# One batch loop rescheduled: scores ahead of top-k, a second value bank, context work moved to the turn before

## The chip, the cores and the metric

The kernel runs on one core of a Trainium2 chip. The metric is device time in microseconds from start to end of one execution. The engines are TensorE (PE, with its weight loads as PEld), VectorE (DVE), ScalarE (ACT), GpSimd (POOL) and SyncE (SP), which here only issues DMAs. Each runs its own instruction stream in order, and they meet through semaphores.

## The reference

Two layers on `x` of 8 batches x 512 tokens x 512 features, with a context of 120 keys for each batch. The change is in layer 0:

```python
x = x + tanh(g_xattn[0]) * L0_xattn(layernorm(x), ctx, ctx, ...)   # 16 heads of 32; top 12 of 120 keys
x = x + tanh(g_ffn[0])   * L0_ffn(layernorm(x), w1, b1, w2, b2)    # 512 -> 2048 -> 512, gelu; own weights per batch

# L0_xattn
q, k, v = split_heads(query @ Wq.T + bq), split_heads(key @ Wk.T + bk), split_heads(value @ Wv.T + bv)
rel = einsum('bhqd,bhkd->bhqk', q, k) * scale
threshold = top_k(rel, 12)[0][..., -1:]
attn = softmax(where(rel < threshold, -inf, rel))
out = einsum('bhqk,bhkd->bhqd', attn, v) @ Wo.T + bo
```

Layer 1 (another attention and another MLP) follows on all batches and is the same in both kernels.

## The kernel before

**Arithmetic.** Each float32 operand of a product is split into a high and a low float16 part. `product` issues three matmuls for high x high, low x high and high x low. ScalarE makes the high part (`_hi`, `x_high`, `q_high`, `w1_high`, `hidden_high`), VectorE the low part by a subtraction (`_lo`, `x_low` and so on).

**Turns.** Layer 0 is a software pipeline over the batches. A turn does the attention of batch `b` and the MLP of batch `c = b - 1`. `turns` calls turn 0 with attention alone, then a hardware loop of seven turns with both, then a turn with an MLP alone. Layer 1 starts after a barrier at the end of layer 0.

**Stations.** Inside a turn each engine's stream is written as a list of numbered stations, `k` = 0 to 40. Before the change `FIRST` = `REAR` = 15. At each station an engine issues, in a fixed order, what falls due:

- Stations 0 to 15: one up-projection (`mlp(k)`, `bM` from `xtb` and `w1x`). Stations 0 to 2 also have the context: transposes of `cx` into `bT[0]`, keys (`bS` from `cxt` and `wk`; VectorE adds the bias into `rep`, ScalarE copies it into four places of `kb`, VectorE makes the low half) and values (`bY`, then `v`). Stations 2 to 5 transpose the normalised tokens, 6 to 9 project queries.
- An attention step `s` (0 to 15) is one of four token tiles `t` with one of four groups of four heads. Station 15 + s: scores into `bS` (L442), ScalarE's copy to `sc` (L369), VectorE's top-k (two `MAX8` rounds with `MATCH_REPLACE8` between, L702 to L709). Station 16 + s: ScalarE's exponential (L379), VectorE's mask (L719). Station 17 + s: transposes of the masked weights into `bP` (L511), ScalarE's copy to `pt` (L387). Station 18 + s: values into `bO` (L521).
- For each tile `t`, counted in `r = k - REAR`: normalise (`cx <- bO`, L691) at `r = 7 + 4t`, output transposes (L532) at `8 + 4t`, output projection into `bY` at `9 + 4t`, residual and layernorm statistics (L732, L623) at `10 + 4t`, normalised tile `xn` (L633) at `11 + 4t`, its transposes (L457) at `12 + 4t`, its halves `xtb` at `13 + 4t`.
- `DOWN_AT` lists at which stations the sixteen down-projection pieces stand, each 4 x 3 matmuls of 512 columns. VectorE adds a finished tile to `xb` (`output`, L751), and ScalarE issues the store.

**Order inside a station.** On PE: up-projection, token transposes, queries, scores (L442), transposes of step i (waits for its mask), values, output transposes, output projection, then down pieces. On ACT: splits of weights and hidden tile, score copy, exponential, `pt` copy, and so on. On DVE: splits, normalise, top-k, mask, output split, residual, next tile. An engine that waits holds up all that stands behind in its stream.

**Buffers.** There is one value bank `bO`: the first value matmul of tile `t` waits for tile `t - 1`'s normalisation (`o_norm`). `ao` is the same memory as `cx`, three score buffers `sc` (`NSC`), three hidden buffers `hp`. SP issues for each turn the bias, the context `cx` and the tokens `xin` (both when the last residual is done), then the weight rows.

Of the kernel before, what the change touches and what calls it, by code (L numbers as in the profile page):

```python
# [7 lines left out]
ALU = mybir.AluOpType  # L8
# [6 lines left out]
P = 128  # L15
B = 8
S = 512
# [75 lines left out]
def layer0(nc, io):  # L93
# [6 lines left out]
    with ExitStack() as ctx:  # L100
# [39 lines left out]
        cx = sb("cx", [P, D])  # L140
        cxt = [sb(f"cxt{h}", [P, NK, KEYS], F16) for h in "hl"]
# [13 lines left out]
        ao = cx  # L155
# [7 lines left out]
        hp = [sb(f"hp{i}", [P, S]) for i in range(3)]  # L163
# [6 lines left out]
        bQ = [bS, bY]  # L170
        bM = [pb("bM0"), pb("bM1")]
# [44 lines left out]
        def turns(eng, turn):  # L216

            turn(0, None)
            with eng.Fori(0, B - 1) as c:
                turn(c + 1, c)  # L220
            turn(None, B - 1)

        @block.sync
        def _(sp):
# [5 lines left out]
            def turn(b, c):  # L230
# [12 lines left out]
                if b is not None:  # L243
                    hold(res1, b, 0)
                    sp.dma_start(cx[0:KEYS, :], io["ctx_1024"][b]).then_inc(ld_c, 16)
                    sp.dma_start(xin[:], x_v[b]).then_inc(ld_x, 16)
                if c is not None:
# [24 lines left out]
        def _(pool):  # L272
# [23 lines left out]
            def turn(b, c):  # L296
# [11 lines left out]
        def _(act):  # L308
# [11 lines left out]
            def turn(b, c):  # L320
                def x_high(n):
                    wait(act, xt_ps, b, n + 1)
                    t, u = n % NT, (1 + n if n < NT else 1)
# [15 lines left out]
                def hidden_high(c, m):  # L339
# [4 lines left out]
                    if m >= 3:  # L344
                        wait(act, h_lo, c, m - 2)
                    nc.scalar.activation(hp[m % 3][:], bM[m % 2][:], ACT.Gelu_apprx_tanh, bias=b1[:, m:m + 1], scale=1 / WS)
# [3 lines left out]
                def attention(k):  # L350
                    s, r = k - FIRST, k - REAR
                    if k == 0:
                        wait(act, cxt_ps, b, 1)
                        nc.scalar.activation(cxt[0][:], four(bT[0][:, 0:NK * KEYS]), ACT.Copy).then_inc(cx_hi.sem, 1)
                    if k == 1:
                        wait(act, k_full, b, 1)
# [3 lines left out]
                        ins.then_inc(k_hi.sem, 1)  # L360
                    if 2 <= k < 2 + NT:
                        x_high(k - 2)
# [31 lines left out]
                    if r % 4 == 1 and 0 <= (r - 13) // 4 < NT:  # L394
                        x_high(NT + (r - 13) // 4)
# [1423 lines left out]
```

## Time and profile before

| | us |
|---|---|
| Median of 3 runs (lowest, highest) | 3313.79 (3300.41, 3314.52) |
| The profiled execution | 3313.26 |
| Its span, first to last instruction | 3311.4 |
| TensorE matmuls busy | 2711.2 (82%) |
| VectorE busy | 1962.9 (59%) |
| ScalarE busy | 1333.0 (40%) |
| Mean granted TensorE clock | 0.906 |

How to read it: a timeline row is start, duration, engine, line, operation, output and inputs, shapes, count, and in brackets the idle time of that engine before it with what ended it. Matmuls overlap, so the price of one in a row of many is the distance between starts. The granted clock is 1.00 at 2.4 GHz and 0.50 at 1.2 GHz; a stretch's mean lies between.

### The profile page before, as it was taken

To read this page: it belongs to the slowest core of one execution; us is meant where nothing else is said; L and a number is where in the kernel's file an instruction comes from. 1 tells how busy PE (TensorE), PEld (TensorE's weight loads), DVE (VectorE), ACT (ScalarE), POOL (GpSimd) and SP (SyncE) were. 2 spreads that over 40 slices of the span, in tenths; PEclk is the share of its full clock that TensorE was granted. 3 is DMA by queue.
4 is the path that set the end of the run, shared out by engine and by line. 5 is a ranking of instruction groups with operands and counts; after the bars stand their busy time and mean duration, and the time that the engine had idled before them with its cause. 6 is when DMAs were issued, how large, how long until landed. Compare 5 with 4: busy or idle time off the path is not lost. (4 is left out here: it accounts for less than half of the span.)

```text
span 3311.4 us, 47624 instructions
## 1 busy us (share of the span) xinstructions
PE 2711.2 (82%) x15456; PEld 1505.6 (45%) x15456; DVE 1962.9 (59%) x5750; ACT 1333.0 (40%) x2643; POOL 380.7 (11%) x468
## 2 busy tenths in 40 slices
PE   3788888888888788889348888988879898887988
PEld 2544444453544444454125445463544546444463
DVE  4768575766857576674246555474655647465472
ACT  3454353635435363644253333333323334332332
POOL 1000000000000000000003021130312213031120
PEclk8698898989898898989659999999999999989999
DMA  2030211203031130303410000000000000000000
GB/s 73 1 118 14 92 53 58 87 10 122 14 100 45 59 86 32 104 10 121 151 55 1 16 14 17 13 1 17 13 17 13 17 1 13 17 13 17 13 1 13
DMA packets 66959, 135.03 MB, mean 41 GB/s; under 512 B 8137, under 2 KB 9161, under 8 KB 64688
## 3 DMA queue, kind: packets, MB, share of 16 engines
q1 hardware_dynamic: 62032, 123.23, 11.7%
q10 hardware_dynamic: 4224, 8.39, 0.7%
q8 instruction: 152, 2.49, 0.3%
q0 software_dynamic: 480, 0.34, 0.1%
q14 instruction: 71, 0.58, 0.1%
HBM read 106.77 MB, written 16.78 MB: 37 GB/s over the span
## 5 line engine op out<-in xcount | busy, mean ns | idle before, releaser
L441 PE MATMUL bM<-w2xl,hxh 128*128 128x512 f16 x512 | 217.1, 424 | 0.0
L440 PE MATMUL bM<-w2xh,hxh 128*128 128x512 f16 x512 | 216.8, 423 | 0.0
L442 PE MATMUL bM<-w2xh,hxl 128*128 128x512 f16 x512 | 215.5, 421 | 0.0
L299 POOL TENSOR_TENSOR rstd<-vare,half 128x1 f32<-128x1 f32 x64 | 42.5, 664 | 1454.7 <-DVE vare L627 1454.7
L369 ACT ACTIVATE sc<-bS 128x480 f32<-128x480 f32 x128 | 73.0, 570 | 299.1 <-PE bS L442 294.8
L521 PE MATMUL bO<-v,pt 120*128 120x32 f32 x1024 | 148.1, 292 | 47.8 <-DVE cx L691 47.8
L1271 ACT ACTIVATE l_qkth<-l_bT 128x512 f16<-128x512 f32 x128 | 76.5, 598 | 274.9 <-PE l_bT L1466 274.9
L521 PEld LDWEIGHTS bO<-v,pt 120*128 120x128 f32 x1024 | 147.2, 221 | 54.4 <-ACT pt L387 22.2
L702 DVE MAX8 top<-sc 128x8 f32<-128x120 f32 x512 | 107.2, 274 | 101.0 <-ACT sc L369 100.7
L1194 POOL TENSOR_TENSOR l_ex<-l_sc,l_smax 128x480 f32<-128x480 f32 x128 | 126.4, 987 | 334.4 <-DVE l_smax L1736 333.5
L379 ACT ACTIVATE ex<-sc,nb 128x120 f32<-128x120 f32 x512 | 160.4, 384 | 4.0
L511 PE MATMUL bP<-ident,ex 128*120 128x128 f32 x512 | 89.6, 302 | 69.1 <-DVE ex L719 68.9
L719 DVE SCALAR_TENSOR_TENSOR ex<-sc,top,ex 128x120 f32<-128x120 f32 x512 | 143.7, 339 | 0.0
L706 DVE MATCH_REPLACE8 rep<-top,sc 128x120 f32<-128x120 f32 x512 | 131.2, 270 | 2.1 <-issue 2.1
L1676 DVE TENSOR_TENSOR l_qktl<-l_bT,l_qkth 128x512 f16<-128x512 f32 x128 | 88.0, 687 | 68.9 <-ACT l_qkth L1271 68.8
L1466 PE MATMUL l_bT<-l_ident,l_qk 128*128 128x128 f32 x512 | 84.0, 289 | 49.2 <-POOL l_qk L1168 34.1
L1323 PE MATMUL l_bW<-l_owh,l_aoth 128*128 128x512 f16 x256 | 98.4, 384 | 31.2 <-DVE l_xr L1755 31.2
L440 PE MATMUL bM<-xtbh,w1x0h 128*128 128x512 f16 x192 | 78.3, 408 | 55.3 <-issue 51.6
L746 DVE TENSOR_TENSOR hxl<-hp,hxh 128x512 f16<-128x512 f32 x128 | 88.4, 691 | 58.0 <-ACT hxh L347 58.0
L1659 DVE CAST l_hx1h<-l_rl 128x512 f16<-128x512 f32 x64 | 27.3, 427 | 158.9 <-ACT l_rl L1256 158.8
L1669 DVE TENSOR_TENSOR l_rm<-l_bU,l_trig 128x512 f32<-128x512 f32 x128 | 82.2, 684 | 63.0 <-PE l_bU L1456 61.7
L1659 DVE CAST l_hx0h<-l_rl 128x512 f16<-128x512 f32 x64 | 34.2, 534 | 139.0 <-ACT l_rl L1256 139.0
(412 smaller groups left out, 7643.9 us busy)
## 6 DMA issues: line engine op xcount, KB each, us to landing
w1r<-w SPq DMA_DIRECT2D x128, 256.0 KB, 2.7
w2r<-w SPq DMA_DIRECT2D x128, 256.0 KB, 2.6
xin<-x SPq DMA_DIRECT2D x8, 1024.0 KB, 5.8
xb<-xr SPq DMA_DIRECT2D x8, 1024.0 KB, 4.7
mid<-xb ACTq DMA_DIRECT2D x8, 1024.0 KB, 4.9
l_xin<-mid SPq DMA_DIRECT2D x8, 1024.0 KB, 6.0
out<-l_xo SPq DMA_DIRECT2D x8, 1024.0 KB, 4.2
l_xo<-L_ffn_w_fc SPq DMA_DIRECT2D x2, 1024.0 KB, 6.5
```

What stands on the lines that cost most here:

```text
L379: ins = nc.scalar.activation(ex[i % 2][:, j, :], sc[i % NSC][:, j, :], ACT.Exp, bias=nb[:, i % 2, j:j + 1], scale=EXP0)
L440: mm(out, lhs(0), rhs(0), start=(k == 0), stop=False)
L441: mm(out, lhs(0), rhs(1), start=False, stop=False)
L442: return mm(out, lhs(1), rhs(0), start=False, stop=(k == n - 1))
L511: ins = nc.tensor.transpose(bP[0:KEYS, j * P:(j + 1) * P], ex[i % 2][:, j, :], ident[:])
L521: ins = mm(bO[:, col:col + HD0], pt[i % 2][0:KEYS, j, :], v[0:KEYS, col:col + HD0], start=True, stop=True)
L702: ins = vec.max(top1[s % NSC][:, j, :], sc[s % NSC][:, j, :])
L706: ins = vec.match_replace(rep[:, j, :], top1[s % NSC][:, j, :], sc[s % NSC][:, j, :], LOWEST)
L719: ins = vec.scalar_tensor_tensor(ex[i % 2][:, j, :], sc[i % NSC][:, j, :], top2[i % NSC][:, j, TOP - 9:TOP - 8], ex[i % 2][:, j, :], ALU.i ...
L746: vec.tensor_tensor(hx[1][:, m, :], hp[m % 3][:], hx[0][:, m, :], ALU.subtract).then_inc(h_lo.sem, 1)
L1194: nc.gpsimd.tensor_tensor(ex[s % 3][:], sc[s % 2][:], smax[:, s % 2, :].unsqueeze(2).to_broadcast([P, HG, KEYS]), ALU.subtract)\
L1323: mm(out, lhs(0), rhs(0), start=(k == 0), stop=False)
```

## The change

All of it is in layer 0; what is computed stays the same.

- **Scores earlier.** `LAG` 1 becomes 3, so scores and their copies stand at station 13 + s. Top-k starts at station 14 + s (`TOPK_AT`); exponential, mask, transposes and values stay where they were. Five score buffers instead of three.
- **Two value banks.** `bV = [bO, bT[1]]`, by `t % 2`. The value matmuls of tile `t` wait for the normalisation of tile `t - 2`. `ao` gets memory of its own; the late token transposes all use `bT[0]`.
- **Context a turn earlier.** The context work of the next batch (`nxt`) stands at `r` = 18 (transposes), 20 (keys) and 23 (values) of the turn before, in the bank `bP`; that of batch 0 stands ahead of turn 0. The context load for the next batch is issued behind the token load.
- **Later stations.** The transposes of the second layernorm move from `12 + 4t` to `14 + 4t`, their halves from `13 + 4t` to `15 + 4t`; a turn has 43 stations. Down pieces: twelve between `r` = 1 and 15, then `r` = 18, 22, 24 and 25.
- **Loop.** Six rounds instead of seven; the seventh turn, which has no next batch, is written out behind the loop.
- Two hidden buffers instead of three.

```diff
-LAG = 1
+AO_T, WO_AT, RES_AT, NORM_AT, XT_AT, XLOW_AT = 8, 9, 10, 11, 14, 15
+CX_AT, K_AT, V_AT = 18, 20, 23
+LAG = 3
 FIRST = NM - LAG
+TOPK_AT = FIRST + 1
 REAR = NM - 1
-STATIONS = REAR + STEPS + 10
-DOWN_AT = [REAR + n for n in (1, 2, 3, 4, 5, 6, 8, 10, 11, 12, 14, 15, 16, 18, 19, 20)]
+STATIONS = REAR + STEPS + XLOW_AT - 3
+DOWN_AT = [REAR + n for n in (1, 2, 3, 4, 6, 7, 8, 10, 11, 12, 14, 15, 18, 22, 24, 25)]
-NSC = 3
+NSC = 5
...
+        ao = sb("ao", [P, D])
-        ao = cx
-        hp = [sb(f"hp{i}", [P, S]) for i in range(3)]
+        hp = [sb(f"hp{i}", [P, S]) for i in range(2)]
+        bV = [bO, bT[1]]
...
-            turn(0, None)
-            with eng.Fori(0, B - 1) as c:
-                turn(c + 1, c)
-            turn(None, B - 1)
+            turn(0, None, 1)
+            with eng.Fori(0, B - 2) as c:
+                turn(c + 1, c, c + 2)
+            turn(B - 1, B - 2, None)
+            turn(None, B - 1, None)
...
+                if nxt is not None:
+                    hold(cxt_ps, b, 1)
+                    sp.dma_start(cx[0:KEYS, :], io["ctx_1024"][nxt]).then_inc(ld_c, 16)
...
+                def context(d, n):
+                    if n == CX_AT:
+                        pe.wait_ge(ld_c, d * 16 + 16)
+                        wait(pe, pt_copy, d, 0)
...
+                    if n == K_AT:
+                        wait(pe, cx_lo, d, 1)
+                        wait(pe, s_copy, d, 0)
...
-                        if g == 0 and t:
-                            wait(pe, o_norm, b, t)
+                        if g == 0 and t >= 2:
+                            wait(pe, o_norm, b, t - 1)
...
-                            ins = mm(bO[:, col:col + HD0], pt[i % 2][0:KEYS, j, :], v[0:KEYS, col:col + HD0],
+                            ins = mm(bV[t % 2][:, col:col + HD0], pt[i % 2][0:KEYS, j, :], v[0:KEYS, col:col + HD0],
...
+                if c is None:
+                    for n in (CX_AT, K_AT, V_AT):
+                        context(b, n)
                 for k in range(STATIONS):
...
                     if b is not None:
                         attention(k)
+                    if nxt is not None:
+                        context(nxt, k - REAR)
```

## Rows read from the trace of the kernel before

**Rows 1.** Stretches of the span: each engine's busy time, TensorE's granted clock, DMA.

```profile
core 0: us, PE busy (x) PEld busy (x) DVE busy (x) ACT busy (x) POOL busy (x), PEclk, DMA share, GB/s
827.10:910.20 83.10, 73.59 (x374) 42.11 (x375) 67.45 (x370) 37.03 (x104) 1.10 (x2) 0.86 0.04 14
...
22.00:179.90 157.90, 103.49 (x454) 67.94 (x455) 99.45 (x455) 56.38 (x137) 4.88 (x8) 0.71 0.08 26
```

**Rows 2.** TensorE's timeline at turn borders: last token transposes, first up-projection.

```profile
start us, us, engine line op out<-in xcount [idle before <-releaser]
179.89 0.61 PE L440 MATMUL bM<-xtbh,w1x0h 128*128 128x512 f16 x1 [1.49 <-DVE xtbl L640]
...
753.22 0.58 PE L440 MATMUL bM<-xtbh,w1x0h 128*128 128x512 f16 x1 [8.33 <-issue]
...
934.87 1.12 PE L457 MATMUL bT<-ident,xn 128*128 128x128 f32 x4 [3.26 <-DVE xn L633]
944.55 0.59 PE L440 MATMUL bM<-xtbh,w1x0h 128*128 128x512 f16 x1 [8.57 <-issue]
...
1508.34 1.11 PE L457 MATMUL bT<-ident,xn 128*128 128x128 f32 x4 [3.25 <-DVE xn L633]
1511.62 0.58 PE L440 MATMUL bM<-xtbh,w1x0h 128*128 128x512 f16 x1 [2.16 <-DVE xb L751]
```

**Rows 3.** TensorE's timeline in the front of one turn: keys, a wait, first scores.

```profile
760.34 0.22 PE L440 MATMUL bS<-cxth,wkh 128*128 128x120 f16 x1
...
762.81 0.22 PE L442 MATMUL bS<-cxth,wkl 128*128 128x120 f16 x1
...
773.75 0.66 PE L457 MATMUL bT<-ident,xn 128*128 128x128 f32 x4 [2.31 <-DVE xn L633]
...
817.70 0.37 PE L440 MATMUL bS<-kbh,qth 128*128 128x480 f16 x1
```

**Rows 4.** VectorE's timeline: a split, one top-k round, one mask; the last mask.

```profile
826.94 0.69 DVE L766 SCALAR_TENSOR_TENSOR w2xl<-w2r,w2xh 128x512 f16<-128x512 f32 x1
827.54 0.84 DVE L702 MAX8 top<-sc 128x8 f32<-128x120 f32 x4
...
830.45 0.33 DVE L719 SCALAR_TENSOR_TENSOR ex<-sc,top,ex 128x120 f32<-128x120 f32 x1
...
831.49 0.69 DVE L766 SCALAR_TENSOR_TENSOR w2xl<-w2r,w2xh 128x512 f16<-128x512 f32 x1
...
909.80 0.35 DVE L719 SCALAR_TENSOR_TENSOR ex<-sc,top,ex 128x120 f32<-128x120 f32 x1
```

**Rows 5.** Waits grouped by waiter and releaser, 827.1 to 910.2.

```profile
engine line waited for: us in total, times, longest us
...
DVE top L702 <- ACT sc L369: 11.8, 7, 5.2
...
PE bP L511 <- DVE ex L719: 7.2, 6, 4.0
PE bO L521 <- DVE cx L691: 6.2, 3, 3.0
```

**Rows 6.** TensorE's timeline: one station of the middle; one matmul of a slow piece.

```profile
897.34 0.65 PE L511 MATMUL bP<-ident,ex 128*120 128x128 f32 x4 [0.20 <-DVE ex L719]
897.82 0.98 PE L521 MATMUL bO<-v,pt 120*128 120x32 f32 x8
898.64 0.38 PE L440 MATMUL bM<-w2xh,hxh 128*128 128x512 f16 x1
898.86 0.38 PE L441 MATMUL bM<-w2xl,hxh 128*128 128x512 f16 x1
...
901.23 0.37 PE L440 MATMUL bS<-kbh,qth 128*128 128x480 f16 x1
901.43 0.37 PE L441 MATMUL bS<-kbl,qth 128*128 128x480 f16 x1
...
907.37 0.63 PE L440 MATMUL bM<-w2xh,hxh 128*128 128x512 f16 x1
```

**Rows 7.** VectorE's timeline in the end of the turn: the last residual.

```profile
931.65 0.75 DVE L732 SCALAR_TENSOR_TENSOR xr<-bY,gs,xin 128x512 f32<-128x512 f32 x1 [3.47 <-PE bY L541]
```

**Rows 8.** ScalarE's timeline: score copy, then the exponentials of an earlier step.

```profile
832.65 0.57 ACT L369 ACTIVATE sc<-bS 128x480 f32<-128x480 f32 x1 [3.77 <-PE bS L442]
...
833.36 1.25 ACT L379 ACTIVATE ex<-sc,nb 128x120 f32<-128x120 f32 x4
```

More of the change, by code:

```diff
@@ L343, in hidden_high @@
                         wait(act, b2_lo, c, 0)
-                    if m >= 3:
-                        wait(act, h_lo, c, m - 2)
-                    nc.scalar.activation(hp[m % 3][:], bM[m % 2][:], ACT.Gelu_apprx_tanh, bias=b1[:, m:m + 1], scale=1 / WS)
+                    if m >= 2:
+                        wait(act, h_lo, c, m - 1)
+                    nc.scalar.activation(hp[m % 2][:], bM[m % 2][:], ACT.Gelu_apprx_tanh, bias=b1[:, m:m + 1], scale=1 / WS)
                     nc.scalar.activation(hx[0][:, m, :], bM[m % 2][:], ACT.Gelu_apprx_tanh, bias=b1[:, m:m + 1], scale=1 / WS)\
                         .then_inc(h_read.sem, 1)
[L350 to L356, printed above, removed]
+                def context(d, n):
+                    if n == CX_AT:
+                        wait(act, cxt_ps, d, 1)
+                        nc.scalar.activation(cxt[0][:], four(bP[:, 0:NK * KEYS]), ACT.Copy).then_inc(cx_hi.sem, 1)
+                    if n == K_AT:
+                        wait(act, k_full, d, 1)
                         for j in range(HG):
@@ L360, in attention @@
                         ins.then_inc(k_hi.sem, 1)
+                def attention(k):
+                    s, r = k - FIRST, k - REAR
                     if 2 <= k < 2 + NT:
@@ L464, in queries @@
                     elif g == 1:
-                        wait(pe, v_done, b, 1)
+                        wait(pe, res1, b, 0)
                     else:
@@ L509, in attention @@
                             wait(pe, pt_copy, b, i)
+                        else:
+                            wait(pe, v_done, b, 1)
                         for j in range(HG):
@@ L572, in mlp @@
                             mm(bM[t % 2][:], upper[:], b2w[:], start=False, stop=True).then_inc(z_ps.sem, 1)
+                if c is None:
+                    for n in (CX_AT, K_AT, V_AT):
+                        context(b, n)
                 for k in range(STATIONS):
@@ L578, in turn @@
                         attention(k)
+                    if nxt is not None:
+                        context(nxt, k - REAR)
                     if c is not None and k >= NM:
@@ L608, in _, with turn @@
             dve.wait_ge(s_setup, 1)
-            def turn(b, c):
+            def turn(b, c, nxt):
                 chain.n = 0
@@ L668, in attention @@
                         ins.then_inc(k_lo.sem, 1)
-                        wait(dve, v_ps, b, 1)
-                        vec.tensor_scalar(v[0:KEYS, :], bY[0:KEYS, :], 1 / WS, None, ALU.mult).then_inc(v_done.sem, 1)
+                        wait(dve, v_ps, d, 1)
+                        vec.tensor_scalar(v[0:KEYS, :], bP[0:KEYS, :], 1 / WS, None, ALU.mult).then_inc(v_done.sem, 1)
+                def attention(k):
+                    r = k - REAR
+                    if k == 0:
+                        dve.wait_ge(ld_x, b * 16 + 16)
                     if k < NT:
@@ L769, in mlp @@
                         output({NM + 7: 0, NM + 8: 1, NM + 15: 2}[k])
+                if c is None:
+                    for n in (CX_AT, K_AT, V_AT):
+                        context(b, n)
                 for k in range(STATIONS):
@@ L778, in turn @@
                         attention(k)
+                    if nxt is not None:
+                        context(nxt, k - REAR)
                     if c is not None and k >= NM:
```

115 lines of the change are left out of this document (58 added, 57 removed).

## The prediction

> **What bounds the kernel now.** I read the clock and the stretches first, then TensorE's order of instructions over one turn, then the grouped waits, then VectorE's order. Layer 0 is eight batches. Turn 0 does the attention of batch 0 alone, seven turns do the attention of one batch with the MLP of the batch before, and a last one does an MLP alone. The seven run from the first up-projection at 179.89 to the one at 1511.62, so 1331.7 us; a loop turn lasts 944.55 - 753.22 = 191.3 us [rows 2]. Layer 1 begins after that and is not touched. The profiled execution took 3313.3 us with a span of 3311.4; the median of the runs shown is 3313.8, so sums made on the trace carry over.
>
> I cut a turn into three. The **front** goes from the first up-projection to the end of the first mask (826.9, where the next VectorE instruction starts [rows 4]): 73.7 us. The **middle** goes to the end of the last mask (909.80 + 0.3): 83.2 us. The **end** goes to the next turn's first up-projection: 34.4 us. The front is TensorE's: it has the next piece of work at hand nearly always. The middle is a duel. VectorE waits 11.8 us in 7 waits for a copied score tile, and TensorE waits 7.2 us in 6 waits for masks and 6.2 us in 3 waits for the normalised output that frees the single value bank [rows 5]. In this stretch the granted clock is 0.86, so 0.28 x 83 = 23 us of it went by at 1.2 GHz [rows 1]; a matmul of 512 columns then takes 0.63 where it takes 0.38 [rows 6]. The end is a chain: last output projection, residual (931.65), statistics, last transpose (934.87), and then 9.7 us until the next matmul, 8.57 of them idle with nothing to wait for [rows 2, 7]. At the exit of the loop the same place takes 1511.62 - 1508.34 = 3.3 us [rows 2]. So jumping back costs TensorE some 6.4 us.
>
> **The change, part by part.**
>
> *Front.* The first score matmul starts at 817.70, 64.5 us into the turn [rows 3]. Ahead of it TensorE loses the key projection (760.34 to 762.86, 2.5 us), the value projection (13 matmuls of 512 columns at 0.22, 2.8 us), the context transposes (as four probability transposes, 897.34 to 897.82, 0.5 us) and two up-projections, since scores stand two stations earlier (12 matmuls each, 2.6 us, the price of a down piece, 898.64 to 901.23) [rows 3, 6]. The wait of 2.3 us for a normalised tile at 773.75 [rows 3] came while VectorE split keys and values; with that gone the first tile's statistics run before the first up-projection has ended, so I drop it. 64.5 - 2.5 - 2.8 - 0.5 - 5.2 - 2.3 = 51.2 us. From there VectorE must do three top-k rounds instead of two before the first mask (2.9 each, 827.54 to 830.45), the mask (1.0), six weight and hidden splits of 0.6 (826.94 to 827.54) that now come in between [rows 4], and wait first for score, copy and one weight copy, some 2.3: 8.7 + 1.0 + 3.6 + 2.3 = 15.6. New front: 66.8 us, 6.9 less. TensorE has by then done the first down piece and waits some 5 us for that mask, as it waits 4.0 at worst now [rows 5]; a low clock follows it.
>
> *Middle.* VectorE's own work is 83.2 - 11.8 = 71.4 us, less the one top-k round that went to the front: 68.5. Three edits work on the waits. Scores two stations ahead (with five score buffers for three) mean that top-k finds its tile ready. Two value banks mean that the first value matmul of a token tile no longer waits for the normalisation. Of the 16 down pieces 12 stay here, on all but three of stations 16 to 30, with the stations of output projections kept free. Is TensorE fast enough? A station with a piece is score 0.6 (three matmuls at 0.20), transposes 0.48, values 0.82 and piece 2.6: 4.5 us [rows 6]. VectorE's is 2.9 + 1.0 = 3.9, with a split 4.5, with residual and statistics over 6 [rows 4]. TensorE's sum for the middle is 11 pieces (28.6), 13 scores (7.8), 15 transposes (7.2), 13 value rounds (10.7), two output projections (5.6) and three tile transposes (1.4): 61.3 us. So VectorE sets the middle, if the exponentials come in time. ScalarE is a queue, and the exponential of step i stands behind the copy of score i + 3, as it stood behind that of i + 1. Copy to end of exponential is 832.65 to 834.61, 2.0 us [rows 8]. From one mask to the mask two later the path is transposes, values, piece, score, copy and exponential, mask: 0.5 + 0.8 + 2.6 + 0.6 + 2.0 + 1.0 = 7.5, and handovers; VectorE's own two stations are 7.8 to 9.1. It fits at 2.4 GHz, by about a microsecond. At 1.2 GHz the piece alone takes 2.6 us more and it doesn't fit, so each stretch of low clock behind a TensorE wait passes one to three microseconds on. I count three such waits (before the first mask; at the station without a piece; where residual, statistics and an output meet). The bounds are 0 and 11.8 us, all of today's waits; I take 2.5, nearer to 0, because the waits of 5.2 us and the next largest stand behind value-bank waits that the change takes away. New middle: 71.0 us.
>
> *End.* Counted from the last mask: values and the third output projection end at 4.5, the last value round at 5.4, the context transposes at 6.3; VectorE's residual, statistics, last normalisation and split reach 9.7; output transpose to 10.4; keys (2.5) to 13.0; last output projection (2.8) to 15.8; then without a wait a tile transpose 0.5, a piece 2.6, values 2.8 and two pieces with bias of 2.8: 27.3. The last tile is normalised 3.2 us after the projection, at 19.0 (931.65 to 934.87 [rows 2, 7]), and waits for TensorE, not the other way round. With the 9.7 us of the jump, which starts when the last transpose is sent: 37.0, so 2.6 more than now. The same by subtraction: 34.4, plus 5.8 of context work, less the 3.2 us that TensorE waits there now. Four pieces stand in this stretch before and after. ScalarE's key copies and VectorE's key split come with it; both engines are idle then, and if that cover were gone they would cost up to 5 us. The context load is issued behind the input load by SP; its semaphore was met a turn ago, so nothing queues behind it.
>
> A turn is then 66.8 + 71.0 + 37.0 = 174.8 us. The loop has six rounds instead of seven, with the seventh turn written out. Five turns with the jump: 874.0. One without: 168.4. The written-out one has no context work and no jump: its end is 22.1 + 3.3 = 25.4, in all 163.2. Sum 1205.6, against 1331.7: 126 us gained. One jump fewer is 6.4 of this.
>
> On that jump the trace and the Trainium skill differ. "Advanced Engine Details and Errata", section Control Flow Timing, gives about 108 ns for a compare-and-branch. By that figure the dropped jump would be worth nothing and the time 6 us higher; the rows at the two places decide.
>
> *Turn 0* (157.9 us at a mean clock of 0.71 [rows 1]): the context goes ahead of everything, where its waits were covered by statistics (+3); its end takes the next context, the keys ahead of the last projection (+3); the middle may win back up to its own score waits, which the same causes make, say 5. I take 0, bounds -5 and +6.
>
> Sum: 3313.3 - 126 = **3187 us**.
>
> **Rivals.** *The exponentials keep the engines tied.* If ScalarE's order decides, the mask still waits for a score that TensorE sends late, and all 11.8 us come back: 9.3 x 7 = 65 more, 3252 us. For it: the one microsecond of room. Against: two of the three waits in TensorE's order are gone. *The clock stays low, and the kernel is slower.* TensorE is left with 61.3 us of work in a middle of 71, so it stops briefly at nearly each mask. If that keeps it at 1.2 GHz throughout, the middle is 122 us and the time 3187 + 7 x 51 = 3544. It decides from a middle of 89 us (18 us a turn is all the gain), which needs 28 of the 61 us done at half speed, some 56 us of the stretch. The rows show 23 us now, with more waits than will be left. "TensorE: Matmul & The Clock Gate", section A second HAM failure mode: psum-queue depth-cycling, says that frequent short stops between groups of matmuls make the clock swing; by that rule the time is this rival's, and the trace so far agrees only in part. *The start stays as it is*: if the wait at 773.75 has another cause, it costs 2.3 x 7 = 16 us: 3203.
>
> **How the numbers follow.** Forecast: 0.66, of which 0.10 is the third rival, inside its spread. Middle 0 to 6 over its work, turn 0 by its bounds: 3165 to 3234. Exponentials (3252): 0.20. Low clock: 0.06. Something unpriced that takes most of the gain (3260 to 3330): 0.06. Better than all bounds: 0.02. The range 3150 to 3260 takes in the first two. A measurement here can tell about 0.5%, 16.6 us, from no change. Faster 0.91, the same 0.03, slower 0.06.
>
> **What would show it.** A turn of about 175 us between first up-projections; the first score 51 us into it; grouped waits of top-k for scores near zero; no value matmul waiting for the normalised tile; TensorE without a gap from the last mask to the last transpose, and then the jump's idle time as before; a granted clock in the middle above 0.86. I am wrong if masks wait for exponentials by microseconds, if the clock there is below 0.8, or if the jump grows.

## The result and the profile after

| | before | after |
|---|---|---|
| Median of the runs, us | 3314.2 | 3144.0 |
| Lowest, highest | 3300.4, 3316.6 | 3141.1, 3146.9 |
| The profiled execution, its span | 3313.3, 3311.4 | 3146.2, 3144.4 |
| Mean granted TensorE clock | 0.906 | 0.923 |

The ratio after to before is 0.9495, 95% interval 0.9467 to 0.9523: 5% faster. The time lies 43 us below the forecast of 3187 and 6 us below the lower end of the range.

The same three stretches of a turn in the kernel after, front, middle and end, and then turn 0 (columns as in [rows 1]):

```profile
core 0: us, PE busy (x) PEld busy (x) DVE busy (x) ACT busy (x) POOL busy (x), PEclk, DMA share, GB/s
680.30:745.50 65.20, 60.28 (x283) 27.38 (x283) 47.06 (x124) 46.57 (x85) 3.17 (x4) 0.99 0.44 142
745.50:817.20 71.70, 68.21 (x374) 41.91 (x374) 64.44 (x355) 36.23 (x103) 1.10 (x2) 0.89 0.06 16
817.20:847.50 30.30, 27.36 (x186) 16.87 (x185) 15.33 (x29) 7.33 (x13) 1.10 (x2) 1.00 0.17 54
22.00:175.60 153.60, 102.34 (x518) 69.35 (x518) 103.12 (x462) 59.06 (x142) 4.88 (x8) 0.74 0.09 28
```

and the two later stretches of the kernel before, of which the last was not among the rows:

```profile
753.20:826.90 73.70, 66.39 (x342) 31.95 (x341) 48.77 (x112) 48.04 (x87) 3.18 (x4) 0.98 0.35 108
910.20:944.50 34.30, 22.53 (x128) 13.16 (x126) 11.39 (x21) 5.11 (x9) 1.10 (x2) 0.84 0.25 86
```

The middle fell from 83.1 to 71.7 us, with a clock of 0.89 for 0.86, and in it VectorE's busy time is 64.4 of 71.7. The end carries 58 matmul rows more (the context work) and is still 4 us shorter: TensorE, busy 22.5 of 34.3 us there, is now busy 27.4 of 30.3, at a clock of 1.00. That last line is the one the forecast did not see coming.

TensorE's timeline of the changed kernel, where [rows 2 and 3] stand for the kernel before: the first score, the wait for the first mask, and three turn borders (inside the loop, at its exit, and behind the written-out turn):

```profile
start us, us, engine line op out<-in xcount [idle before <-releaser]
680.28 0.39 PE L458 MATMUL bM<-xtbh,w1x0h 128*128 128x512 f16 x1 [2.07 <-DVE xb L783]
...
729.67 0.37 PE L458 MATMUL bS<-kbh,qth 128*128 128x480 f16 x1
...
745.63 1.11 PE L537 MATMUL bP<-ident,ex 128*120 128x128 f32 x4 [4.15 <-DVE ex L751]
764.22 1.11 PE L537 MATMUL bP<-ident,ex 128*120 128x128 f32 x4 [1.56 <-DVE ex L751]
797.49 0.65 PE L537 MATMUL bP<-ident,ex 128*120 128x128 f32 x4 [1.80 <-DVE ex L751]
...
844.66 0.38 PE L597 MATMUL bM<-b2w,upper 128*128 128x512 f16 x1
844.87 0.60 PE L478 MATMUL bT<-ident,xn 128*128 128x128 f32 x4
847.55 0.39 PE L458 MATMUL bM<-xtbh,w1x0h 128*128 128x512 f16 x1 [2.07 <-DVE xb L783]
...
1179.38 0.60 PE L478 MATMUL bT<-ident,xn 128*128 128x128 f32 x4
1182.15 0.38 PE L458 MATMUL bM<-xtbh,w1x0h 128*128 128x512 f16 x1 [2.16 <-DVE xb L783]
...
1341.09 0.60 PE L478 MATMUL bT<-ident,xn 128*128 128x128 f32 x4
1343.85 0.38 PE L458 MATMUL bM<-xtbh,w1x0h 128*128 128x512 f16 x1 [2.16 <-DVE xb L783]
```

A loop turn is 847.55 - 680.28 = 167.3 us for 191.3. The first score stands 49.4 us into it, for 64.5. From the last transposes to the next up-projection it takes 2.7 us whether the loop jumps back (844.87) or not (1179.38); before, it took 9.7 and 3.3. The idle time that nothing released, 8.57 us [rows 2], is gone, and what is left waits for VectorE's write of `xb`.

TensorE's and VectorE's waits in the middle, grouped (waiter, releaser, us, times, longest), of which [rows 5] are the counterpart:

```profile
PE bP L537 <- DVE ex L751: 7.5, 3, 4.1
DVE ex L751 <- ACT ex L392: 3.6, 4, 2.3
...
DVE top L741 <- DVE rep L738: 0.5, 1, 0.5
```

Top-k no longer waits for scores (11.8 us before), no value matmul waits for the normalised tile (6.2 us before), and the masks wait 3.6 us for exponentials.

### The profile page after: what moved, and what is told of

Its sections match the earlier page's. It is cut to its first block, busy times and chain, and to the rows that moved or that the text cites. A ratio compares the mean times of both kernels' runs of the same rounds, so it can differ in the third digit from the quotient of the medians.

```text
span 3144.4 us, 47366 instructions
## 1 busy us (share of the span) xinstructions
PE 2664.8 (85%) x15456; PEld 1498.9 (48%) x15456; DVE 1956.2 (62%) x5750; ACT 1332.0 (42%) x2643; POOL 380.0 (12%) x468
## 4 chain that ended last, share of the span: by engine, by line
PE 22%; issue 17%; POOL 5%; DVE 4%; ACT 2%; POOLq 0%; DMA 0%; DVEq 0%
PE l_bS L1455 1%; PE l_bS L1456 1%; PE l_bW L1456 1%; PE l_bW L1455 1%; POOL l_qk L1204 1%; POOL l_qk L1205 1%; PE l_bT L1380 1%; POOL l_xo L1221 1%; POOL l_ex L1231 1%; DVE l_stat L1612 1%; PE l_bW L1360 1%; PE l_bW L1361 1%; PE l_bW L1362 1%; PE l_bO L1562 1%; PE l_bU L1471 1%
## 5 line engine op out<-in xcount | busy, mean ns | idle before, releaser
L459 PE MATMUL bM<-w2xl,hxh 128*128 128x512 f16 x512 | 208.6, 407 | 0.0
L460 PE MATMUL bM<-w2xh,hxl 128*128 128x512 f16 x512 | 207.2, 405 | 0.0
L751 DVE SCALAR_TENSOR_TENSOR ex<-sc,top,ex 128x120 f32<-128x120 f32 x512 | 144.1, 338 | 26.8 <-ACT ex L392 26.7
L1696 DVE CAST l_hx1h<-l_rl 128x512 f16<-128x512 f32 x64 | 27.3, 427 | 158.8 <-ACT l_rl L1293 158.8
L1696 DVE CAST l_hx0h<-l_rl 128x512 f16<-128x512 f32 x64 | 34.2, 535 | 138.8 <-ACT l_rl L1293 138.8
L741 DVE MAX8 top<-rep 128x8 f32<-128x120 f32 x512 | 107.5, 273 | 15.3 <-DVE rep L738 2.7
L537 PEld LDWEIGHTS bP<-ident,ex 128*120 128x120 f32 x512 | 67.6, 151 | 102.1 <-DVE ex L751 86.9
L1291 ACT ACTIVATE l_rl<-l_bW,l_fsc 128x512 f32<-128x512 f32 x64 | 44.0, 687 | 152.8 <-PE l_bW L1441 152.8
```

Source lines behind the costliest of these rows:

```text
L459: mm(out, lhs(0), rhs(1), start=False, stop=False)
L460: return mm(out, lhs(1), rhs(0), start=False, stop=(k == n - 1))
L537: ins = nc.tensor.transpose(bP[0:KEYS, j * P:(j + 1) * P], ex[i % 2][:, j, :], ident[:])
L741: ins = vec.max(top2[s % NSC][:, j, :], rep[:, j, :])
L751: ins = vec.scalar_tensor_tensor(ex[i % 2][:, j, :], sc[i % NSC][:, j, :], top2[i % NSC][:, j, TOP - 9:TOP - 8], ex[i % 2][:, j, :], ALU.i ...
```

## The experiments

**The lead of the scores.** The changed kernel with the old distance:

```diff
-LAG = 3
+LAG = 1
-TOPK_AT = FIRST + 1
+TOPK_AT = FIRST
```

> The changed kernel with scores back at the station of their top-k (LAG 1, top-k at station 15 + s); banks, context, pieces and loop as changed. If the lead is what took VectorE's waits away, waits of top-k for scores come back by 5 to 9 us in the middle and the front grows by about 2: 9 us a turn, about 3207 us, turn 0 included. If the second value bank alone did it, only the front's 2 us show: about 3158 us.

Measured: 3205.2 us, ratio to before 0.9703 (0.9672 to 0.9735). Its middle is 77.8 to 80.7 us, its front 63.6 in the turns between the first and the last. The waits of one middle, grouped:

```profile
DVE top L734 <- ACT sc L382: 7.8, 7, 4.0
```

The seven waits of top-k for scores are back. The lead is worth 61 us, and the forecast's reason for the middle holds: the seven middles are 51 us longer together. The rest is a balance that I had not expected: the fronts, which should have grown, are 10 us shorter, the ends 16 us longer, and turn 0 takes 7 us more.

**One value bank.**

```diff
-        bV = [bO, bT[1]]
+        bV = [bO, bO]
...
-                        if g == 0 and t >= 2:
-                            wait(pe, o_norm, b, t - 1)
+                        if g == 0 and t:
+                            wait(pe, o_norm, b, t)
```

> The changed kernel with one value bank again (both names on one bank, the wait for the tile just before). If TensorE's waits for the normalised output matter, they come back as three of 2 to 3 us in a turn with a low clock behind them, and 3 to 6 us of each pass to VectorE: 3165 to 3190 us. If VectorE's queue alone sets the middle, TensorE's waits stay its own and the time stays within 7 us of 3144.

Measured: 3160.0 us, ratio 0.9555 (0.9522 to 0.9589). TensorE's waits for the normalisation come back, over the whole of layer 0:

```profile
PE bO L547 <- DVE ao L722: 25.1, 16, 2.2
```

but the middle stays at 71.1 to 72.0 us in six of seven turns; most turns are 170.5 for 167.3, with 1.6 us more in the front and 1.4 in the end. The time lies between the two expectations, 16 us over the changed kernel. With the scores ahead, VectorE sets the middle, and a stop of TensorE there costs little. That the bank matters at all was seen rightly; that it matters in the middle was not.

**The context work in its own turn's front.** The next batch's context is taken out of the end, and each batch's done at stations 0 to 2 of its own turn:

```diff
                     if b is not None:
+                        if k < 3:
+                            context(b, (CX_AT, K_AT, V_AT)[k])
                         attention(k)
-                    if nxt is not None:
-                        context(nxt, k - REAR)
...
-                if nxt is not None:
-                    hold(cxt_ps, b, 1)
-                    sp.dma_start(cx[0:KEYS, :], io["ctx_1024"][nxt]).then_inc(ld_c, 16)
```

> The changed kernel with each batch's context work at stations 0 to 2 of its own turn, as before (same bank bP, loads as before), all else as changed. TensorE then has 5.8 us more in the front and as much less in the end. If the end has room for it because its chain waits anyhow, 5 us a turn come back, 3178 us. If TensorE is busy through the end, as the trace of the changed kernel shows, the move was worth only the waits that the context makes in the front, 0 to 3 us a turn: 3144 to 3165 us.

Measured: 3180.4 us, ratio 0.9606 (0.9579 to 0.9632), 36 us over the changed kernel. The front is 73.6 to 77.8 us for 65.2, the end 26.7 to 27.4 for 30.3. In the front, TensorE's timeline has an old wait again:

```profile
693.84 0.61 PE L451 MATMUL bM<-xtbh,w1x0h 128*128 128x512 f16 x1 [3.68 <-issue]
715.52 0.65 PE L471 MATMUL bT<-ident,xn 128*128 128x128 f32 x4 [2.38 <-DVE xn L653]
```

The wait of 2.38 us for a normalised tile is that of [rows 3] (2.31): it belongs to the context work in the front, and the rival by which it had another cause falls. Part of the 36 us is another thing: 3.68 us without a releaser at the turn's start, where the changed kernel has none. A code packet starts 2.3 us ahead of that row, the sign of the waits for code that are told of below, so this run mixes two things. The turn that leaves the loop has no such wait; it takes 172.1 us for 167.3, so the place of the context work by itself is worth some 4.8 us a turn.

**The late pieces.** So where do 6.7 us of the end go? My theory after reading the two traces: when the last transposes are sent, the kernel before has nothing else queued, so the jump back starts then and TensorE stands; the changed kernel has ready pieces queued, so its sequencer (which hands the stream's instructions to the engine) reaches the jump earlier, while TensorE works them off. The trace's record of the sequencer has the jump's branch at 934.97 before, 0.1 us behind the start of the last transposes, and at 841.97 after, 2.9 us ahead of them. First the changed kernel without late pieces:

```diff
-DOWN_AT = [REAR + n for n in (1, 2, 3, 4, 6, 7, 8, 10, 11, 12, 14, 15, 18, 22, 24, 25)]
+DOWN_AT = [REAR + n for n in (1, 2, 3, 4, 6, 7, 8, 10, 11, 12, 14, 15, 16, 18, 19, 20)]
```

> The changed kernel with the last four down pieces at r = 16, 18, 19 and 20, as they stood before, instead of 18, 22, 24 and 25. Theory (the jump back is hidden): the branch of TensorE's stream runs while TensorE still works off matmuls that are ready in its queue; with the pieces gone from behind the last output projection, the last token transposes wait for their normalised tile again, the branch can only run once they are sent, and the jump shows: the end is about 36 us in turns that jump back against 30.3 in the changed kernel, some 6 us shorter in the turn that leaves the loop, 3144 + 5 x 6 = 3174 us in all. Rival (the jump itself became cheaper, whatever stands ahead of it): all ends stay within 2 us of each other, about 30 us, 3144 us.

Measured: 3159.9 us, ratio 0.9578 (0.955 to 0.9605); ends of 32.4 to 33.1 in the turns that jump, and of 32.5 in the turn that leaves the loop, which should have been 6 us shorter. Then the kernel before with late pieces:

```diff
-DOWN_AT = [REAR + n for n in (1, 2, 3, 4, 5, 6, 8, 10, 11, 12, 14, 15, 16, 18, 19, 20)]
+DOWN_AT = [REAR + n for n in (1, 2, 3, 4, 5, 6, 8, 10, 11, 12, 14, 15, 16, 18, 22, 23)]
```

> The kernel before with one edit: its last two down pieces move from r = 19 and 20 to r = 22 and 23, behind the last output projection. Theory (the jump back is hidden by ready work): the last transposes no longer wait (3.3 us), and the jump's 6.4 us are hidden too; the end falls from 34.4 to about 26 in the six turns that jump back and by 2 in the last one: about 3314 - 53 = 3261 us. Rival (the jump keeps its price in the old code): only the wait goes, 2 to 3 us a turn: 3293 to 3299 us.

Measured: 3281.7 us, ratio 0.9927 (0.9904 to 0.9949); ends of 28.8 to 32.2 for 34.5. At the border, the changed kernel without late pieces (a turn that jumps, then the turn that leaves the loop), and the kernel before with them:

```profile
859.25 0.61 PE L458 MATMUL bM<-xtbh,w1x0h 128*128 128x512 f16 x1 [4.53 <-DVE xb L783]
...
1200.82 0.59 PE L458 MATMUL bM<-xtbh,w1x0h 128*128 128x512 f16 x1 [4.62 <-DVE xb L783]
```

```profile
931.06 0.58 PE L440 MATMUL bM<-xtbh,w1x0h 128*128 128x512 f16 x1 [8.36 <-issue]
```

Both moved by about half of what the theory wanted. The pieces matter (16 and 32 us; in turns 1 to 7 of the traces 22 and 20), but in the changed kernel not for the theory's reason. Without them, the turn that doesn't jump waits as long as those that do, and all wait for VectorE's `xb`. It stands in VectorE's queue behind four key splits, the values and two more splits, 1195.34 to 1200.68 in the turn that leaves the loop; with late pieces TensorE has work while these run. (The forecast had priced the splits at up to 5 us, were their cover gone; it is 2.1 us a turn.) So this run doesn't show that the pieces hide the jump: without them it lies under VectorE's work. And the kernel before with late pieces still has 5.7 to 9.1 us of idle time (8.36 in the row). Something else separates the two kernels at this place.

**The loop's start in the code.** The kernel before fetches two packets on the queue that the profile calls `instruction`, 16 KB each, between its last transposes and its next up-projection (at 938.32 and 942.08); the branch is over at 940.8, then come three register operations and one weight load, and then nothing for 3.4 us. So the idle time has two parts, the jump and a wait for the code behind the loop's first few lines. Whether there is a second part would depend on where in such a 16 KB piece the loop starts: on how many instructions TensorE has ahead of it. A first try put no-ops there: 100 in the kernel before, 123 in the changed kernel, 100 in the kernel before with late pieces.

```diff
+            for _ in range(100):
+                pe.nop(nofuse=True)
```

> The kernel before with 100 no-operations ahead of everything on TensorE's stream (TensorE waits there for the weights anyway), so that the loop's first instruction sits at another place in the stream. The trace of before shows two fetches of instructions at each jump back: the branch ends 5.0 to 5.8 us after it starts, one weight load follows, then 3.4 us pass and a second 16 KB fetch lands before the next. If the second is there because the loop's first instructions end a fetched block, it goes: 3.4 us in each of six jumps, 3293 us against 3314. Rival (a jump always costs two fetches, and the changed kernel only hides them): 3314 us as before.

> The changed kernel with 123 no-operations ahead of everything on TensorE's stream, which by counting instructions puts the loop's first instruction where it sits in the kernel before. If the place decides whether a second fetch is needed, a gap of about 3.4 us comes back after each of the five jumps, of which some 1.5 us lie under the wait for VectorE's last output: 2 us a turn, 3154 us, and the turn that leaves the loop stays as it is. Rival (place is nothing): 3144 us.

> The kernel before with its last two down pieces behind the last output projection (r = 22 and 23) and with the 100 no-operations. Both causes are then mended in the old kernel. If jump price is branch under ready work plus second fetch, the ends of the turns that jump come down to within 2 us of the 25.3 us of the turn that leaves the loop: 3282 - 6 x 4 = 3258 us. If the branch can't be hidden, they stay 4 us above it: 3275 us or more.

Measured: 3310.0 us, ratio 1.0002 (0.9982 to 1.0022); 3134.3, 0.9476 (0.9445 to 0.9507); 3284.0, 0.9919 (0.9892 to 0.9946). The traces show none of the no-ops on TensorE, and the turns are as long as in the kernels that these were made from, so the three count as repeats and say nothing on the question. Then, with real instructions, while TensorE waits for the weights (52 transposes in the kernel before, 62 in the changed one):

```diff
             pe.wait_ge(s_setup, 1)
+            for _ in range(52):
+                nc.tensor.transpose(bP[:, 0:P], ident[:], ident[:])
             pe.wait_ge(s_bias, 4)
```

> The kernel before, with 52 transposes of the identity into an unused bank ahead of turn 0, while TensorE waits for the weights: some 104 instructions more on TensorE's stream ahead of the loop, nothing else. Theory A, the idle time at the loop's jump has two parts, the jump (5.0 to 5.8 us) and then a second one of 3.4 us because the loop's first lines end four instructions behind its start and the next piece of code must be brought in: with the loop's start moved by some 104 instructions the second part goes, the idle of 8.57 us ahead of each turn's first up-projection falls to about 5.2, turns 2 to 7 save 3.4 us each, 20 us in all: 3294 us, ratio 0.994. Theory B, where the loop's start lies doesn't matter, or it is laid out anew: no change, 3314 us.

> The changed kernel, with 62 such transposes (some 124 instructions) ahead of turn 0. Theory A: its loop starts far from the end of its piece of code, which is why it shows no second idle part at the jump; moved by some 124 instructions, it gets one of 3.4 us behind the jump, of which 2.2 us lie beside the wait for VectorE's xb (2.07 us at 847.55): turns 2 to 6 lengthen by 1 to 2 us, 5 to 10 us in all: 3149 to 3154 us. Theory B: no change, 3144 us.

Measured: the kernel before becomes faster, 3293.1 us, ratio 0.9941 (0.9921 to 0.9962); the changed one slower, 3162.9 us, ratio 0.954 (0.9513 to 0.9567). Rows of the waits over the whole layer and the border's last row, first the kernel before, then with the 52 transposes:

```profile
PE bM L440 <- issue: 51.6, 6, 8.8
```

```profile
PE bM L440 <- issue: 28.2, 6, 5.1
...
922.85 1.12 PE L459 MATMUL bT<-ident,xn 128*128 128x128 f32 x4 [3.25 <-DVE xn L635]
928.34 0.61 PE L440 MATMUL bM<-xtbh,w1x0h 128*128 128x512 f16 x1 [4.37 <-issue]
```

The six idle times lose 23.4 us together, 3.9 each, and only one code packet (925.63) lies at the border. In the changed kernel with its 62 transposes the row that it did not have appears:

```profile
PE bM L458 <- issue: 16.1, 5, 3.4
...
851.76 0.60 PE L480 MATMUL bT<-ident,xn 128*128 128x128 f32 x4
855.81 0.39 PE L458 MATMUL bM<-xtbh,w1x0h 128*128 128x512 f16 x1 [3.45 <-issue]
```

Extra work ahead of the loop made one kernel faster and the other slower, as the theory said of each. The second cost more than expected, 19 us for 5 to 10: in the profiled executions turns 1 to 7 grew by 10.5 us, the rest lies behind them, 6 us of it in layer 1, and isn't explained.

To see that it is the place and not the added instructions, half the transposes in the changed kernel:

```diff
+            for _ in range(32):
+                nc.tensor.transpose(bP[:, 0:P], ident[:], ident[:])
```

> The changed kernel with 32 transposes (some 64 instructions) ahead of turn 0. Theory: what counts is that the loop's start lies near the end of its piece of code, which some 124 instructions bring about and 64 do not: no idle time without releaser at the first up-projection, 3140 to 3150 us, as the changed kernel. Rival, the transposes themselves cost time, or any shift does: some 10 us more, 3154 us.

Measured: 3146.4 us, ratio 0.9494 (0.9425 to 0.9562); the loop's turns are 167.3 us, as in the changed kernel without the transposes, and that row is absent. So it isn't the transposes themselves: 62 of them bring the wait, 32 don't. That the loop's first lines end a piece of code in the one case and not in the other is inferred from the packets and the gap behind the branch; no run reads the code's addresses.

**Both causes at once.** The late pieces taken out and the 62 transposes put in, that is, the changed kernel with neither of its two advantages at the jump:

```diff
-DOWN_AT = [REAR + n for n in (1, 2, 3, 4, 6, 7, 8, 10, 11, 12, 14, 15, 18, 22, 24, 25)]
+DOWN_AT = [REAR + n for n in (1, 2, 3, 4, 6, 7, 8, 10, 11, 12, 14, 15, 16, 18, 19, 20)]
...
+            for _ in range(62):
+                nc.tensor.transpose(bP[:, 0:P], ident[:], ident[:])
```

> The changed kernel with both causes taken away: its last four down-projection pieces at the four places where the kernel before has them, and 62 transposes (some 124 instructions) ahead of turn 0, which bring the loop's start back to the end of its piece of code. Theory: the two add, since without the pieces nothing covers the second idle time: end 36 to 37 (33 with the pieces early, plus 3.4), front and middle as with the pieces early (66.8, 71.4), turns about 174.5, which is the turn that was forecast: 3180 to 3190 us. Rival, the two have one cause and do not add: end 33, 3160 to 3168 us.

Measured: 3192.4 us, ratio 0.963 (0.9562 to 0.9698). The end of one turn, and the stretches of that turn:

```profile
865.00 0.63 PE L480 MATMUL bT<-ident,xn 128*128 128x128 f32 x4 [0.70 <-DVE xtbl L672]
873.76 0.61 PE L458 MATMUL bM<-xtbh,w1x0h 128*128 128x512 f16 x1 [8.13 <-issue]
...
699.60:766.40 66.80, 61.87 (x283) 27.88 (x283) 45.28 (x118) 45.32 (x83) 3.14 (x4) 0.98 0.40 126
766.40:837.80 71.40, 67.55 (x375) 41.42 (x375) 64.41 (x356) 36.27 (x103) 1.10 (x2) 0.90 0.05 16
837.80:873.80 36.00, 27.17 (x187) 16.78 (x187) 17.05 (x34) 8.64 (x15) 1.28 (x3) 0.90 0.21 71
```

The 8 us of idle time are back, and the turn is as long as forecast: 66.8, 71.4 and 36.0 us. Singly the two cost 16 and 19 us, together 48 (in turns 1 to 7: 22, 11 and 43). The other way round, the kernel before with both:

```diff
-DOWN_AT = [REAR + n for n in (1, 2, 3, 4, 5, 6, 8, 10, 11, 12, 14, 15, 16, 18, 19, 20)]
+DOWN_AT = [REAR + n for n in (1, 2, 3, 4, 5, 6, 8, 10, 11, 12, 14, 15, 16, 18, 22, 23)]
...
+            for _ in range(52):
+                nc.tensor.transpose(bP[:, 0:P], ident[:], ident[:])
```

> The kernel before with its last two pieces late and 52 transposes (some 104 instructions) ahead of turn 0. Theory: the gains add, 3281.7 less 20 us (six jumps of 3.4): 3257 to 3265 us, ends of the jump turns 25 to 29. Rival, once the pieces hide the jump the second idle time costs nothing: 3280 us.

Measured: 3269.1 us, ratio 0.9877 (0.981 to 0.9943), with a lowest run of 3258; ends of 26.1 to 26.6 us in the six turns that jump, for 34.5. The time lies between theory and rival, and its interval takes in both; the ends are the theory's. The gains of 32 and 21 us give 45 together.

From the traces of these eight kernels (ends in us). The turn that leaves the loop does the same work without the jump, so the distance between the last two columns is what the jump costs there:

| Kernel | Pieces | Transposes ahead | Turns 1 to 7 | End, turns that jump | End, turn that leaves |
|---|---|---|---|---|---|
| before | early | 0 | 1331.7 | 34.2 to 34.7 | 28.1 |
| before | late | 0 | 1311.9 | 28.8 to 32.2 | 25.3 |
| before | early | 52 | 1311.2 | 30.3 to 31.0 | 28.1 |
| before | late | 52 | 1284.6 | 26.1 to 26.6 | 25.3 |
| after | late | 0 | 1168.2 | 30.3 | 30.4 |
| after | early | 0 | 1190.3 | 32.4 to 33.1 | 32.5 |
| after | late | 62 | 1178.8 | 31.3 to 31.7 | 30.4 |
| after | early | 62 | 1211.1 | 35.7 to 37.2 | 32.5 |

Late pieces do hide most of the jump where it lay bare: it costs 0.8 to 1.3 us for 2.2 to 3.0 (rows 4 and 3), and 0.9 to 1.3 for 3.2 to 4.7 (rows 7 and 8). The place of the loop's start is worth 3 to 4 us where the pieces are early. The last column also falls with late pieces, by 2.8 and 2.1 us, and that has nothing to do with the jump: with them TensorE waits less for VectorE's last tiles.

**More pieces in the middle.** The middle's three waits for masks (4.15, 1.56 and 1.80 us) leave TensorE at half clock (granted 0.50) behind them. Thirteen pieces in the stations instead of twelve, then fourteen:

```diff
-DOWN_AT = [REAR + n for n in (1, 2, 3, 4, 6, 7, 8, 10, 11, 12, 14, 15, 18, 22, 24, 25)]
+DOWN_AT = [REAR + n for n in (1, 2, 3, 4, 5, 6, 7, 8, 10, 11, 12, 14, 15, 22, 24, 25)]
```

> The changed kernel with the ninth..thirteenth down-projection pieces moved: a piece also at the fifth station behind the first mask's, and three pieces left at the end of the turn in place of four. Theory: the ready pieces hide the jump, of which three are still enough (the last transposes are queued 2.9 us after the jump starts), and a piece in the station that has none fills the idle time of 1.56 us (764.22) and keeps the clock up there: end 27.7 (30.3 less one piece, 2.6), middle 70 to 72, turns 162 to 165, 3110 to 3126 us. Rival, each piece taken from the end lays the jump bare again: end 30 or more, turns 167 or more, 3144 us or more.

```diff
+DOWN_AT = [REAR + n for n in (1, 1, 2, 3, 4, 5, 6, 7, 8, 10, 11, 12, 14, 15, 24, 25)]
```

> As the kernel with thirteen pieces in the stations, and a fourteenth at the first mask's station, two pieces left for the end. Theory: it fills the idle time of 4.15 us at the first mask (741.48 to 745.63), end 25 to 28, middle unchanged, front unchanged: turns 160 to 164, 3095 to 3125 us. Rival, two pieces are too few to hide the jump: end 30 or more, 3130 us or more.

Measured: thirteen 3140.9 us, ratio 0.9483 (0.945 to 0.9515), no change against twelve; fourteen 3115.3 us, ratio 0.9411 (0.9373 to 0.9449), 0.9% below the changed kernel. Thirteen have the rival's end (32.4 us) and turns (167.3 us); fourteen have the rival's end (30.4 us) and the theory's time and turns (163.8 us). The rivals' reason isn't borne out, since from the last transposes to the next up-projection it is still 2.7 us. Middle and end of a turn with fourteen pieces, and the row that sets its end:

```profile
735.30:803.50 68.20, 65.25 (x387) 39.65 (x387) 64.02 (x356) 36.32 (x104) 1.10 (x2) 0.97 0.06 17
803.50:833.90 30.40, 24.84 (x162) 17.17 (x161) 15.23 (x29) 7.25 (x13) 1.10 (x2) 0.89 0.18 53
...
813.86 1.09 PE L557 MATMUL bT<-ident,ao 128*128 128x128 f32 x4 [3.34 <-issue]
```

With both, the middle falls to 68 us and its clock rises to 0.96 and 0.97 (with fourteen, the stop at the first mask is 1.56 us for 4.15); but the end does not shorten by the pieces that left it. In its place the transposes of the last attention output wait 3.34 us, where the changed kernel's wait 0.75 (at 827.64): the piece that left `r` = 18 had stood in front of them. The same shift of the code tells whether that is a wait for code as well (the fourteen pieces, with this added):

```diff
+            for _ in range(32):
+                nc.tensor.transpose(bP[:, 0:P], ident[:], ident[:])
```

> The kernel with fourteen pieces in the stations, with 32 transposes (some 64 instructions) ahead of turn 0. Its waits show an idle time of 3.3 us once in each of eight turns at the transposes of the attention output, released by nothing that the profile shows. Theory: it is the code's border, as at the jump, and shifting the code moves it to where it is hidden or to another instruction: the 26.1 us in that row fall below 10, and if no other row takes them up, 3090 to 3105 us. Rival, it belongs to these transposes themselves: row and time unchanged, 3115 us.

Measured: 3105.9 us, ratio 0.938 (0.9317 to 0.9443). The interval overlaps that of the fourteen pieces, though its four runs (3104 to 3108) lie below theirs (3108 to 3128); the loop's turns are the same 163.8 us. The row, two lines further down in this kernel, is unmoved:

```profile
PE bT L559 <- issue: 26.1, 8, 3.3
```

So my theory is wrong there and the rival right. VectorE's timeline of the kernel with fourteen pieces shows what stands ahead of it, the normalisation of that tile and the low half of an earlier token tile:

```profile
812.01 0.69 DVE L722 TENSOR_TENSOR ao<-bT,rinv 128x512 f32<-128x512 f32 x1
...
813.07 0.68 DVE L670 TENSOR_TENSOR xtbl<-bT,xtbh 128x512 f16<-128x512 f32 x1
```

The first ends at 812.70, the second at 813.75, and the transposes follow at 813.86: the program has them wait for both (`x_lo` too), since the token tile and the transposed output share the bank `bT[0]`. A row that says "issue" can therefore be a wait for an engine as well as one for code. At 3106 to 3115 us this is the fastest version measured.

## Why the prediction was right in direction and short in size

| us | forecast | after | both undone |
|---|---|---|---|
| Front | 66.8 | 65.2 | 66.8 |
| Middle | 71.0 | 71.7 | 71.4 |
| End, turn with a jump | 37.0 | 30.3 | 36.0 |
| A loop turn | 174.8 | 167.3 | 174.2 |
| The loop's last turn | 168.4 | 167.3 | 172.4 |
| The written-out turn | 163.2 | 161.7 | 165.3 |
| Turns 1 to 7 | 1205.6 | 1168.2 | 1211.1 |
| First up-projection of all | 179.9 | 175.6 | 175.7 |

- **The step that failed** is the term "with the 9.7 us of the jump, which starts when the last transpose is sent". The 27.3 us ahead of it came out as 30.3 - 2.7 = 27.6. The term itself came out as 2.7 us. In its place the runs showed three things. The branch starts 2.9 us ahead of the last transposes, since late pieces are queued by then; it takes 3.3 to 3.7 us for 5.0 to 5.8 (more on this in the last section); and no wait for code of 3.4 us follows it, which is a matter of where this loop happens to start and nothing that the change is about. What is left is a wait of 2.07 us for `xb`, the same as at the loop's exit. I had counted the late pieces as work and not asked what the sequencer does while TensorE works them off; and I had taken idle time that a row calls "issue" as one price of the jump, though the kernel before pays two there, one of which (3.4 us) hangs on where its loop happens to start. Both were in the trace of before: its sequencer waits for the last normalised tile (3.26 us, [rows 2]) with nothing queued, and two code packets lie at the border. With both taken away the changed kernel takes 3192 us, against 3187 forecast. Part of that nearness is luck: its loop's last turn is 4.0 us longer than forecast and turn 0 4.2 us shorter.
- **The front's** 1.6 us hang on the same thing: behind an idle jump the next up-projections run at half clock (the first takes 0.61 us with both undone, 0.39 after; the granted clock of the turn's first 3.3 us is 0.50 there, 1.00 after).
- **The loop's exit** was put 6.4 us below a jump turn. It saves nothing: with the jump hidden, both wait for `xb`.
- **The middle** was right in size and reason. VectorE sets it; the waits left were forecast at 2.5 us beside 68.5 of its own work, and those for exponentials came to 3.6 beside 68.1. The lead of the scores brings this about; the second value bank does not (71.1 to 72.0 us with one bank). The rival of the exponentials (11.8 us a turn) has a grain of truth, no more. The wait at the first mask is 4.15 us (forecast: some 5), with low clock behind it; three waits were counted and three are there, the first two at the first mask and at the station without a piece, which the thirteenth piece fills.
- **The low clock** did not come: 0.89 in the middle, with three short stops. The rule of the Trainium skill named with that rival ("TensorE: Matmul & The Clock Gate", section A second HAM failure mode: psum-queue depth-cycling) is borne out only in so far as the clock is at half behind those stops.
- **Turn 0** gained 4.3 us, inside its bounds of -5 to +6.
- **The range** had no term for a cheaper jump: the low end of the sum, 3165, came from turn 0 and the middle alone.

Summed: the five turns that jump came out 34.8 us below forecast together, the other two 2.6 and turn 0 4.3. That makes 41.7, for the 41 us missed on the profiled execution (3187 to 3146.2).

## What to carry to other kernels

Ask of each idle time that nothing releases what its parts are, and what the sequencer had queued when it began: ready work placed ahead of a loop's jump hides most of it, and a wait placed there lays it bare. To price a jump, compare the turns that jump with the one that leaves the loop: what both have in common isn't the jump. Where a kernel's turns end in such an idle time, some hundred instructions more or less ahead of the loop can move the time by half a per cent in either direction; compare two versions with that in mind before a gain is put down to the edit. Taking work out of a stretch shortens it only until the next chain (here VectorE's last tiles) ends last.

## What the runs showed of the hardware

- A jump back of TensorE's loop, taken: its branch lasts 5.0 to 5.8 us in the kernel before and 3.3 to 3.7 in the changed one; not taken, at the loop's exit, 0.08. The Trainium skill ("Advanced Engine Details and Errata", section Control Flow Timing) gives some 108 ns for a compare-and-branch; the rows of jumps taken differ, and they decide.
- How long the taken branch lasts goes with the DMA traffic beside it. Its 16 KB packet of code starts 0.9 to 1.6 us behind the branch's start in the 50 jumps of these eighteen traces where the DMA engines' busy share, from 0.5 to 1.5 us behind that start, is 0.25 or less (branch 3.3 to 3.9 us), and 1.8 to 4.8 us behind it in the 46 where the share is 0.91 or more (4.4 to 7.2 us). The branch ends 2.3 to 2.9 us behind that packet's start in all of them. In the kernel before, the 1 MB token load is under way when the branch starts at 934.97 (issued 933.15, landed 938.96); in the changed one it has landed at 840.53, ahead of the branch at 841.97. No run moved that load alone, so the cause is argued from the times. The stretch between branch and packet, before and after:

```profile
935.00:938.30 3.30, 0.99 (x4) 0.58 (x4) 1.77 (x3) 0.60 (x1) 0.00 (x0) 0.50 0.96 346
```

```profile
842.00:842.90 0.90, 0.90 (x6) 0.39 (x4) 0.63 (x1) 0.00 (x0) 0.00 (x0) 1.00 0.06 18
```

- Those packets of 16 KB stand on a queue of kind `instruction` (150 of them in the changed kernel's execution). Some 104 instructions ahead of the loop took a second wait of 3.4 us behind the branch away, some 124 brought one into the kernel that had none, and 64 did not.
- Layer 1, whose code no edit touched, took 1650 to 1672 us in the eighteen traces, by its first matmul and the span's end. The changed kernel with no-ops has the same turns as without and takes 10 us less, with a layer 1 that is 16 us shorter. So of a difference of some ten microseconds between two medians, the part in turns 1 to 7 is the safer measure. This wasn't followed further.
